# New orders in the opening block: bias behind both normalisations, two rotary sums on VectorE, the second sequence's norm inside the block

### Which function is being tuned?

```python
x = x + 0.5 * ffn0(layernorm(x))      # top-1 mixture of 8 experts
x = x + attn0(layernorm(x))           # 6 layers of linear attention
x = x + 0.5 * ffn0(layernorm(x))
x = x + 0.5 * ffn1(layernorm(x))      # 2 layers of local attention and a gated FFN
x = x + attn1(layernorm(x))           # state-space scan
x = x + 0.5 * ffn1(layernorm(x))

# attn0, one layer
h = layernorm(x) * gamma[l] + beta[l]
q, k, v = split(h @ w_qkv[l]); q = softmax(q, axis=1); k = softmax(k, axis=2)
x = einsum('bic,bij->bjc', q, einsum('bic,bjc->bij', k, v)) @ w_out[l] + b_out[l] + x

# ffn1, start of a layer
q, k, v = split(shift_token(x) @ wqkv)
q = l2norm(q) * q_scale; k = l2norm(k) * k_scale
q = q * cos * scale + rotate_half(q) * sin * scale
k = k * cos / scale + rotate_half(k) * sin / scale
```

### What was edited?

In the linear layers GpSimd waits, ahead of the first of its two bias additions, until both normalisations of the pass are done. In the two expert passes some steps change places in the lists of TensorE, VectorE and ScalarE. The steps of the begin start one chunk of the last expert pass earlier (`BESIDE`), with the statistics (step 6) ahead of the chunks. The two additions of the queries' rotary products go from GpSimd (steps 13 and 14) to VectorE (step 15), in the opening block and at the scan's end. The norm of the second sequence goes from the start of the first local attention into the end of the opening block; after the scan it stays where it was.

```diff
@@ -708,7 +708,7 @@
...
     a.rstd = rstd
-    a.hT_ps, a.LAYERS = hT_ps, LAYERS
+    a.hT_ps, a.LAYERS, a.h_ready = hT_ps, LAYERS, h_ready
     return a
...
@@ -722,7 +722,7 @@
...
     C, LAYERS = MOE_CHUNKS, a.LAYERS
-    BESIDE = ((6,), (7, 8), (9, 10), (11,))
+    BESIDE = ((7, 8), (9, 10), (11,), ())
     REST = range(12, 18)
...
@@ -805,8 +805,8 @@
...
             m.spread_mask(pe, 1, 0, 1)
+            m.gate(pe, 1, 1)
             m.up(pe, 1, 0, 2)
-            m.gate(pe, 1, 1)
             m.down(pe, 1, 0, 1)
...
@@ -854,10 +854,10 @@
...
             a.max_k(dve, 0, 0)
+            m.hidden(dve, 0, 1, 3)
             a.inverse_q(dve, 0, 0)
...
             a.scale_WO(dve, 0, 0)
-            m.hidden(dve, 0, 1, 3)
             a.inverse_k(dve, 0, 0)
...
@@ -904,22 +904,27 @@
...
             m.row_statistics(dve, 1, 1)
+            m.normalize(dve, 1, 1)
             m.hidden(dve, 1, 0, 0)
-            m.normalize(dve, 1, 1)
             m.hidden(dve, 1, 0, 1)
...
             m.add_result(dve, 1, 0)
+            settle(dve, m.x_done, 3)
+            follow.dve(dve, 6)
             for c in range(C):
                 m.hidden(dve, 1, 1, c)
-                if c == 0:
-                    settle(dve, m.x_done, 3)
                 for n in BESIDE[c]:
...
             m.add_result(dve, 1, 1)
-            for n in REST:
+            for n in range(12, 16):
                 follow.dve(dve, n)
+            settle(dve, m.x_done, 4)
+            follow.second_statistics(dve)
+            follow.dve(dve, 16)
+            follow.dve(dve, 17)
+            follow.second_apply(dve)
 
...
@@ -959,14 +964,14 @@
...
             a.exp_k(act, LAYERS - 1, 1)
+            m.copy_hT(act, 1, 0)
             a.copy_vT(act, LAYERS - 1, 1)
-            m.copy_hT(act, 1, 0)
             m.top_tanh(act, 1, 0)
...
             m.silu_gate(act, 1, 0, 0)
+            m.copy_hT(act, 1, 1)
             m.silu_gate(act, 1, 0, 1)
-            m.copy_hT(act, 1, 1)
             m.silu_gate(act, 1, 0, 2)
...
@@ -992,6 +997,7 @@
...
                 a.rstd(pool, l, 0)
+                settle(pool, a.h_ready, SEQS * l + 1)
                 a.add_bias(pool, l - 1, 1)
...
@@ -1000,11 +1006,13 @@
...
             m.row_rstd(pool, 1, 1)
+            follow.pool(pool, 6)
             for c in range(C):
...
                 follow.pool(pool, n)
+            follow.second_rstd(pool)
 
...
@@ -1734,6 +1742,9 @@
...
 
+    def of_inner(b):
+        return slice(b * INNER, (b + 1) * INNER)
+
     def of(b):
...
@@ -1878,6 +1889,12 @@
...
           .then_inc(sum_ready[b], 1)
+
+    def add_sin_early(dve, j):
+
+        dve.wait_ge(by_sin_ready[QUERIES], j + 1)
+        half = of_inner(QUERIES)
+        nc.vector.tensor_tensor(qk[:, j, half], qk[:, j, half], by_sin[:, j, half], ALU.add).then_inc(sum_ready[QUERIES], 1)
 
...
@@ -1945,6 +1962,9 @@
...
                 head_squares(dve, 0, 0, j, KEYS)
+        if n == 15:
+            for j in range(T):
+                add_sin_early(dve, j)
         if n in (16, 17):
...
@@ -1968,11 +1988,18 @@
...
             inverse_norms(pool, 0, 0, n - 11, QUERIES)
-        if n in (13, 14):
-            add_sin(pool, 0, 0, n - 13, QUERIES)
         if n == 15:
...
                 inverse_norms(pool, 0, 0, j, KEYS)
+
+    def second_statistics(dve):
+        outer_statistics(dve, 1)
+
+    def second_apply(dve):
+        outer_apply(dve, 1)
+
+    def second_rstd(pool):
+        norm_rstd(k, pool, outer[1], 0)
 
...
@@ -2085,10 +2112,11 @@
...
                 def _(dve):
-                    outer_statistics(dve, 1)
-                    outer_apply(dve, 1)
                     if follow:
                         follow.prepare_dve(dve)
+                    else:
+                        second_statistics(dve)
+                        second_apply(dve)
                     for l in range(LAYERS):
...
@@ -2243,7 +2271,8 @@
...
                 def _(pool):
-                    norm_rstd(k, pool, outer[1], 0)
+                    if not follow:
+                        second_rstd(pool)
                     for l in range(LAYERS):
...
@@ -2274,7 +2303,9 @@
...
     neg_top = total = inv_total = prob = prob_T = oT = f_stats = f_mv = f_var = f_rstd = fh = fhT = gelu = hid = None
-    return Steps(run, begin_pe, begin_dve, begin_act, begin_pool)
+    steps = Steps(run, begin_pe, begin_dve, begin_act, begin_pool)
+    steps.second_statistics, steps.second_apply, steps.second_rstd = second_statistics, second_apply, second_rstd
+    return steps
 
```

### What did one profiled run look like?

One profiled execution on the slowest core, in us unless ns is written; L12 is line 12 of the kernel. 1 busy time (PEld: TensorE's weight loads), 2 busy tenths in 40 slices (PEclk: granted clock), 3 DMA queues, 4 the chain that ended last, 5 costly groups with the idle time before them and its releaser, 6 DMA issues. The chain is left out here.

```text
span 505.9 us, 7789 instructions; the slowest of 8 cores (496.7 to 505.9 us)
## 1 busy us (share of the span) xinstructions
PE 385.8 (76%) x2704; PEld 289.0 (57%) x2704; DVE 342.0 (68%) x837; ACT 252.9 (50%) x725; POOL 189.0 (37%) x164
## 2 busy tenths in 40 slices
PE   4888888878979688787965466867578879777785
PEld 4657777655655565545754345644256458454575
DVE  2466667665747566586754699899966964859643
ACT  1332433442346483494836556845333847358461
POOL 1024333300634506436010244465791730916301
PEclk9997999999977989999899698889879998999999
DMA  8930000000000000000000000000000000000000
GB/s 226 327 113 0 2 2 0 2 1 0 1 2 0 2 1 0 1 2 0 2 1 0 1 1 1 0 1 0 1 2 0 1 2 2 0 2 0 1 1 21
DMA packets 1046, 9.14 MB, mean 18 GB/s; under 512 B 112, under 2 KB 112, under 8 KB 752
## 3 DMA queue, kind: packets, MB, share of 16 engines
q1 hardware_dynamic: 1008, 8.65, 5.5%
HBM read 8.39 MB, written 0.26 MB: 17 GB/s over the span
## 5 line engine op out<-in xcount | busy, mean ns | idle before, releaser
L1879 POOL TENSOR_TENSOR loc_qk_sb<-loc_qk_sb,loc_by_sin_sb 128x512 f32<-128x512 f32 x32 | 44.7, 1397 | 74.4 <-DVE loc_by_sin_sb L1734 74.4
L1389 POOL TENSOR_TENSOR ssm_read_sb<-ssm_state_sb,ssm_c_row_sb 128x512 f32<-128x512 f32 x32 | 42.4, 1326 | 52.5 <-ACT ssm_c_row_sb L1368 24.1
L1885 POOL TENSOR_TENSOR loc_inv_norm_sb<-loc_ss_sb,neg_half_sb 128x8 f32<-128x8 f32 x32 | 56.1, 1758 | 13.2 <-DVE loc_ss_sb L1743 12.7
L186 PE MATMUL psum<-pack_first_sb 128*128 128x128 f32 x348 | 50.8, 305 | 6.6 <-DMA pack_first_sb<-pack_first 6.6
L1854 ACT ACTIVATE loc_prob_sb<-psum,loc_neg_top_sb 128x128 f32<-128x128 f32 x128 | 45.2, 382 | 19.2 <-DVE loc_neg_top_sb L1762 18.9
L186 PEld LDWEIGHTS psum<-pack_first_sb 128*128 128x128 f32 x348 | 49.3, 221 | 9.2 <-DMA pack_first_sb<-pack_first 6.6
L1178 PE MATMUL psum<-ssm_read_sb,pack_first_sb 128*128 128x256 f32 x128 | 38.6, 431 | 4.9 <-DVE ssm_gated_sb L1260 2.5
L1752 DVE SCALAR_TENSOR_TENSOR loc_qk_sb<-loc_inv_norm_sb,loc_qk_sb 128x512 f32<-128x512 f32 x32 | 31.7, 1002 | 12.6 <-POOL loc_inv_norm_sb L1885 11.4
L1592 PE MATMUL psum<-pack_loc_sb,loc_hT_sb 128*128 128x512 f32 x64 | 34.5, 651 | 3.5 <-ACT loc_hT_sb L1827 3.5
L1836 ACT ACTIVATE loc_square_sb<-psum 128x512 f32<-128x512 f32 x32 | 19.5, 610 | 24.8 <-DVE loc_by_sin_sb L1734 16.7
L1644 PEld LDWEIGHTS psum<-loc_kT_sb,loc_qT_sb 64*64 64x64 f32 (+1 forms) x512 | 25.4, 171 | 11.0 <-issue 7.5
(11 more groups left out here) (206 smaller groups left out, 930.5 us busy)
## 6 DMA issues: line engine op xcount, KB each, us to landing
pack_loc_sb<-pack_loc SPq DMA_DIRECT2D x1, 4232.0 KB, 27.9
pack_lin_sb<-pack_lin SPq DMA_DIRECT2D x1, 1926.0 KB, 13.6
pack_moe_sb<-pack_moe SPq DMA_DIRECT2D x1, 768.0 KB, 7.8
pack_ssm_sb<-pack_ssm SPq DMA_DIRECT2D x1, 679.0 KB, 29.1
pack_first_sb<-pack_first SPq DMA_DIRECT2D x1, 332.0 KB, 5.4
x_sb<-x SPq DMA_DIRECT2D x1, 256.0 KB, 3.4
out<-x_sb SPq DMA_DIRECT2D x1, 256.0 KB, 2.0
```

The costliest lines, as they stand in the source:

```text
L186: k.nc.tensor.matmul(out[:, 0:P], k.ident[:], k.ident[:], start=True, stop=True)
L1389: nc.gpsimd.tensor_tensor(read[:, s], state[:, s], c_row[:, s:s + 1, :].broadcast_to([P, C, W]), ALU.mult).then_inc(read_ready, 1)
L1879: nc.gpsimd.tensor_tensor(qk[:, j, half], qk[:, j, half], by_sin[:, j, half], ALU.add)\
L1885: nc.gpsimd.tensor_tensor(inv_norm[:, s, j, of(b)], ss[:, s, j, of(b)], k.neg_half[:, 0:HEADS], ALU.pow)\
```

### How fast was the old version?

| | before |
|---|---|
| time, median of 3 runs | 507.0 us (506.58 to 507.36) |
| the profiled execution's own time | 507.64 us |
| its span, slowest core (core 5) | 505.9 us |
| spans of the 8 cores | 496.7 to 505.9 us |
| busy, of the span | TensorE 76%, VectorE 68%, ScalarE 50%, GpSimd 37% |

### What was predicted before the run?

The prediction took GpSimd, standing between VectorE and TensorE, to set the order where the change acts. Its terms, 1.9 + 0.9 + 0.5 + 0.7 + 2.5 = 6.5 us, gave 500.5 us, between 497.0 and 504.5.

### What happened to the run time?

Change in run time: -1.1%.

The changed kernel took 501.64 us (median of 6 executions, 498.4 to 502.92) against 507.0 us: ratio 0.9887, 95% interval 0.9856 to 0.9919. The forecast was 500.5 us. Executions in which one die of the chip ran at a lower clock throughout are left out of all ratios, in the experiments too. The profiled execution is the fastest of the six: 498.4 us, the slowest core (core 6) 496.6 us, the others from 494.3 us.

A forecast was written before the change was run, and what follows sets the result against it.

The forecast's parts named there:

- Bias behind the normalisations, 1.9 us: Linear layers: without GpSimd's bias addition beside it, the normalisation pair takes 0.60 us, not 0.99; five passes, 1.9 us.
- Expert pass and begin, 0.9 + 0.5 us: Second expert pass: gate first ends VectorE's 0.92 us wait, 0.9 us; earlier begin starts projections earlier, net about 0.5 us.
- the block's end, 0.7 us: End of opening block: keys' scaling no longer waits 0.91 us for GpSimd's powers; 0.7 us after VectorE's added work.
- Sums off GpSimd at the scan's end, 2.5 us: End of scan: VectorE no longer waits 1.16 us for GpSimd's sum, sums take about 0.69 us each on VectorE; 2.5 us.
- The way to a slower kernel, delayed activations and disturbed sums: Expert pass and both ends: VectorE's chain lengthens by more than GpSimd's waits give back; about 509 us, chance of slower 0.06.

### Why was the prediction right, and where its sum was not?

The forecast was 500.5 us and the kernel took 501.64, down from 507.0. The direction and the size were right; most of the sum behind them was not, and the largest cause was not in it. That the total came out so near is luck: of the 6.5 us that were added up, the layers gave their part, and the stretches of the other four terms were not shorter at the median.

The main cause: the time is that of the slowest of eight cores, and in the kernel before that was a core that entered the first local attention with TensorE at the lower clock (granted 0.50, that is 1.2 GHz, for about 14 us) after two short idle times, 0.73 us waiting for VectorE's scaling of the keys and 1.09 us at the border of the blocks. Two of eight cores did so in the profiled execution, and they came 4.9 us late to the third set of scores (29.7 us after the first, against 24.8). With the change the scaling is done before TensorE needs it, the keys' transposes follow the queries' at once, and no core of the profiled execution did so, although 1.1 to 1.4 us of idle time at the border stayed.

With nothing but 3 pairs of fill products (products whose result nobody reads, put in so that TensorE does not stand idle) behind each of the two key transposes in the kernel before, no core of the profiled execution did so either, and the time was 503.23 to 504.39 us, 2.6 to 3.8 us under the 507.0 of before. The spans of single cores in the other executions, of which there is no trace, agree: in eleven executions of before, two to five of the eight cores took 503 us or more; with this fill alone none took over 501.9 us in three executions, and with the whole change none over 501.1 in six. With the end of the opening block and the begin changed alone and the layers as before, the one execution left for the comparison took 502.64 us. So this loss is about half of the 5.4 us or more; the shorter layers are the most likely rest, which is argued and not shown.

Which of the regrouped steps closes the gap is only partly shown: with the two sums put back on GpSimd no core was late by more than 1.4 us, so the sums are not needed for it; the earlier begin and the norm's place were not separated. The slowest core of before, some 7 us behind the median core (505.9 against 498.6 us), had lost 2.0 us already by the end of the first expert pass and lost 1.4 us more at the scan's end, and won back a little elsewhere.

**Bias behind the normalisations, 1.9 us: right in its place, wrong as a gain by itself.** The second pair of normalisations fell from 0.99 to 0.60 us. The layers were 2.5 us shorter with the whole change and 1.5 us with the wait alone. But the wait alone left the time at 507.86 us (ratio 1.0004): the second expert pass and the begin grew by 1.5 us, since TensorE ran at the lower clock for about 7 us at the start of that pass on six cores instead of one, and three of eight cores were still 4.8 us late or more in the first local attention. What a core gains ahead of a place where it may lose 5 us shows in the slowest core only when that loss is gone. The Trainium skill, page "SBUF — State Buffer", section "SBUF: two separate sides", says that VectorE and GpSimd share one pair of ports, and that whichever instruction gets it first holds it to its end while the other waits. The trace agrees: of the pair that took 0.99 us nothing ended before GpSimd's addition did, and without it the pair takes 0.60.

**Expert pass and begin, 0.9 + 0.5 us, and the block's end, 0.7 us: failed.** The step that failed is that VectorE's and GpSimd's waits end the block. Those waits did go (VectorE's for the gate's product fell from 0.92 us to 0.05 or less), and the gate's product came 1.2 us sooner on five cores. But the stretch took 47.6 us instead of 47.4, because TensorE lost its clock once on every core. On five cores it fell in the fill behind the last expert chunk, where 26 products took 4.70 us instead of 3.07; on three it fell earlier, for about 7 us at the start of the expert pass, and was back for the fill, with the same sum. TensorE's last fill, sized for the old order, then came last: the scaled rows were ready at 135.81 us and the transposes began at 136.38, the end of 3.51 us of fill. On one core with the same lists up to there (in the run with fill at the scan's end) the clock did not fall, and the stretch took 45.8 us. With the last fill cut from 15 pairs to 4 the stretch was 45.6 us at the median, 1.8 us under that of before, where I had counted 2.1; the two cores on which the clock fell at the start of the expert pass stayed at 47.2 and 47.3.

**Sums off GpSimd at the scan's end, 2.5 us: failed on most cores.** The step that failed is that the time which VectorE and TensorE wait for GpSimd's sums is the gain. On five cores the stretch was 10.5 us before and 10.6 to 10.8 after, and with the sums back on GpSimd 10.5 at the median; only the three cores that had taken 12.0 to 12.1 gained, 1.5 us at most. The chain did get shorter, but TensorE now idled 2.81 us in one piece, its clock fell there on all eight cores instead of three, and its transposes and last accumulation took 1.85 and 1.92 us at the lower clock; the accumulation takes 1.03 at full speed. With fill in that idle time the stretch was 9.4 us, as it was without it on the two cores of another run (the begin changed alone) on which the clock held; so the sums are worth 1.2 us, not 2.5, where the clock holds. I had also read the slowest core's rows, where the last accumulation was already at the lower clock (1.91 us), as if they held for all cores. The two sums on VectorE took 2.33 us beside GpSimd's 128x512 product of the scan, against 1.28 in the opening block beside its powers.

**The way to a slower kernel, delayed activations and disturbed sums:** both are in the trace (TensorE's wait for the last expert chunk grew from 0.69 to 1.72 us, the sums took 2.33 us), and neither stretch grew by more than 0.3 us at the median.

What stays open: why only some cores of eight lose the clock on the same instruction list, and what the slowest cores of the other five executions (498.3 to 501.1 us) lose, of which there is no trace.

### What carries over to other kernels?

Where the time is that of the slowest core, lay the stretches of all cores side by side before costing a wait: a loss of 5 us on two of eight cores outweighed five gains of 0.4 us on all. A wait taken out ahead of TensorE is a gain only if the engine neither stands behind its own fill nor idles long enough there to lose its clock; size the fill anew with each new order. And a sum that comes out right says little about its terms until each stretch is measured.

### What did the runs show of the hardware?

Idle times of 0.73 and 1.09 us, with 0.66 us of work between them, came before TensorE's fall to 1.2 GHz on two of eight cores, and not on the six others, whose instruction lists are the same and whose idle times were as long (0.73 to 0.75 and 1.09 to 1.31 us); with fill in both, which left 0.45 to 0.66 us of the second, none fell. It stayed there for about 14 us, most of them busy. Longer idle times passed without a fall: 1.1 to 1.4 us at the same border on all eight cores after the change, and 1.72 us in the second expert pass on all eight with the begin changed alone, where with the whole change five fell. The Trainium skill, page "TensorE: Matmul & The Clock Gate", section "What's actually happening", says that the clock has two levels, set by how busy the array has lately been. The stretches agree on the two levels, with 0.50 and 1.00 and mixtures only where it changes (0.59). Fill is itself subject to this: the same 26 products took 3.07 or 4.70 us. Two 128x512 sums on VectorE took 1.28 us beside GpSimd's powers and 2.33 us beside its 128x512 product.
